# Transposing the second half of the adjacencies on VectorE in 32 by 32 blocks, in a graph network of four layers

## The chip, the cores and the metric

The kernel runs on one core of a Trainium2 chip. The metric is the device time of one execution in microseconds; the time before is the median of 3 runs, 270.73 us (270.42 to 270.77). Everything is float32.

## The reference

There are 16 graphs of 512 nodes with 64 features each, x of shape (16, 512, 64), and a dense weighted adjacency A per graph, (16, 512, 512). Four layers follow one another; each ends in a residual and a layer norm over the features.

```
x = layernorm(x + (A / clip(rowsum(A), 1)) @ x)                 # MEAN
x = layernorm(x + (A @ x) @ W1.T)                               # LINEAR
d = rowsum(A) ** -0.5;  L = I - d[:, None] * A * d[None, :]
P0, P1 = I, L;  P2 = 2 L P1 - P0;  P3 = 2 L P2 - P1
x = layernorm(x + sum_k (P_k @ x) @ W2[k] + b2)                 # CHEB0, CHEB1, CHEB2
x = layernorm(x + A @ (x @ W3) + b3)                            # CONV
```

Each graph goes through six products with its own A. The polynomial layer is computed as powers of the scaled adjacency, three products in a row (CHEB0 to CHEB2).

## The kernel before

**Tiling.** Two graphs make a pair q (0 to 7). The product of a pair is A times its features, laid out so that TensorE's stationary operand is a 128 by 64 piece of the features and the moving operand is A transposed, 128 partitions (a quarter of A's columns) by 512 (all of A's rows). A product (L411, matmuls at L436) is 8 matmuls into the bank pt: 4 quarters c times 2 graphs g, each graph on 64 of the output partitions. The result is the transposed product, [feature, node]. ScalarE copies it to pt_sb (L559), and TensorE folds it (L471): it turns it back into rows of nodes with four transposes (L443), or, for LINEAR and CONV, multiplies it by the layer's weights on the way (L457; the narrow form L452 in sections that have only such steps and no jobs). The fold goes to a bank of a ring of six.

**Jobs.** A arrives with its rows on the partitions: load b puts graph b in the buffer a_rows[b % A_BUFS], four rows to a partition. So A is transposed on the chip, in 64 jobs. Job n is quarter c of graph n // 4: TensorE transposes four blocks of 128 by 128 (every fourth column, L394) into one bank of the ring, and ScalarE (L551), or for two jobs of each eight of the first half VectorE (L659), copies the bank to at[q % AT_SLOTS], where all six products of the pair read it. The bank is counted by bank_filled, the copy by at_by_act or at_by_dve. Loads are issued on SyncE's queue, in the order in which they are written there; load b waits until TensorE has turned the last job of graph b - A_BUFS.

**Order.** Jobs 0 to 31 (pairs 0 to 3, EARLY) and the first three MEAN products run first, as the graphs arrive. Then come 23 sections, written out by hand. Section k has two products, then the mixes of CHEB2 steps (L495, L499), then the folds, with the jobs of JOBS_IN[k] between and behind them:

```
    [(MEAN, 3), (LINEAR, 0)], [(LINEAR, 1), (LINEAR, 2)],
    [(LINEAR, 3), (CHEB0, 0)], [(CHEB0, 1), (CHEB0, 2)],
    [(CHEB0, 3), (CHEB1, 0)], [(CHEB1, 1), (CHEB1, 2)],
    [(CHEB2, 0), (CHEB1, 3)], [(CHEB2, 1), (CHEB2, 2)],
    [(CHEB2, 3), (CONV, 0)], [(CONV, 1), (MEAN, 4)],
    [(CONV, 2), (MEAN, 5)], [(CONV, 3), (MEAN, 6)],
    [(MEAN, 7), (LINEAR, 4)], [(LINEAR, 5), (LINEAR, 6)],
```

Sections 12 to 22 go on with pairs 4 to 7 as sections 0 to 8 did with pairs 0 to 3, and end with the CONV steps. Every engine runs through the sections in the same order. VectorE's part of a section: the next power z for CHEB0 and CHEB1 (L725), or the scaling and residual (L677 to L702); then the sum of the squares that ScalarE has made (L707); then, when GpSimd has raised the variance to the power -0.5 (L828), the normalisation (L715), and z for LINEAR (L720). At the end of four of the sections it centres x of a later pair (L645, L652). Two operations of GpSimd per LINEAR and one per CHEB2 work on whole tiles (L835, L848). A store of pair q leaves on SyncE's queue after the normalisation of CONV.

Of the kernel before, what the change touches and what calls it, by code (L numbers as in the profile page):

```python
# [10 lines left out]
SLOTS = 4  # L11
AT_SLOTS = 6
A_BUFS = 4
LAST_SLOTS = 3
# [44 lines left out]


EARLY = 32
JOBS_IN = [4, 4, 2, 1, 1, 1, 1, 2, 5, 5, 4, 2] + [0] * 11
JOBS = [list(range(EARLY + sum(JOBS_IN[:k]), EARLY + sum(JOBS_IN[:k + 1]))) for k in range(len(SECTIONS))]
CENTRE_IN = {5: 4, 6: 5, 7: 6, 8: 7}


def uses_in(section, jobs):

    uses = [("mix", q) for s, q in section if s == CHEB2]
    for n, step in enumerate(fold_order(section)):  # L70
        uses += [("job", jobs[n])] if n < len(jobs) else []
        uses += [("x", step[1])] if step[0] == CHEB0 else []
        uses += [("sum", step[1]) if step[0] == CHEB2 else step]
    return uses + [("job", job) for job in jobs[len(section):]]

# [3 lines left out]
USES += [("job", job) for job in range(24, EARLY)] + [(MEAN, 2)]  # L79
for section, section_jobs in zip(SECTIONS, JOBS):  # L80
    USES += uses_in(section, section_jobs)


def resnorm_kernel(nc, x, adj, w1, w2, b2, w3, b3, out):
# [8 lines left out]

    a_view = adj.rearrange("b (p t) m -> b p t m", p=P)
    x_view = x.rearrange("(q g) (p t) f -> q p g (t f)", g=2, p=P)
    out_view = out.rearrange("(q g) (p t) f -> q p g (t f)", g=2, p=P)

    ctx = ExitStack()
    with ctx:  # L99
# [28 lines left out]
        rowsum = sb("rowsum", [P, cols])  # L128
        clipped = sb("clipped", [P, cols])
        inv_deg = sb("inv_deg", [P, cols])  # L130
# [21 lines left out]
        w_sum = sb("w_sum", [P, 8])  # L152
        w_tmp = sb("w_tmp", [P, 7, feat])

# [71 lines left out]
        def y_before(s, q):  # L226

            upto = NORM_STEPS[:NORM_STEPS.index((s, q))]
            return max((norm_count(*step) for step in upto if step[1] % 2 == q % 2), default=0)

        def fill_count(use):
            return USES.index(use) + 1
# [4 lines left out]
        def by_dve(job):  # L237
            return job < EARLY and job % rows in (2, 5)

# [96 lines left out]
        def _(sp):  # L336
            def load_a(b):
                if b >= A_BUFS:
                    last_job = (b - A_BUFS) * tiles + tiles - 1
                    sp.wait_ge(bank_filled, fill_count(("job", last_job)))  # L340
                sp.dma_start(a_rows[b % A_BUFS][:, :, :], a_view[b]).then_inc(a_loaded[b % A_BUFS], 16)

# [23 lines left out]
            load_a(7)  # L366
            for b in range(8, 14):
                load_a(b)
            load_x(4)
            load_x(5)  # L370
            load_x(6)
            load_a(14)
            load_x(7)
            load_a(15)
# [6 lines left out]
        def _(pe):  # L381
# [4 lines left out]
            def turn(job):  # L386
                q, g, c = place_of(job)
                b = 2 * q + g
                use = ("job", job)
                if c == 0:  # L390
                    pe.wait_ge(a_loaded[b % A_BUFS], 16 * (b // A_BUFS) + 16)
# [19 lines left out]
            def product(s, q):  # L411
# [4 lines left out]
                if s == MEAN:  # L416
                    pe.wait_ge(centred_done, q + 1)
                    pe.wait_ge(at_by_act, act_jobs(q * rows + rows - 1))
                    if q < SLOTS:
                        pe.wait_ge(at_by_dve, dve_jobs(q * rows + rows - 1))  # L420
                    source = centred[k]
# [105 lines left out]

            for section, jobs in zip(SECTIONS, JOBS):
                for step in section:
                    product(*step)  # L530
                for s, q in section:
                    if s == CHEB2:
                        mix(q)

                narrow = not jobs and all(step[0] in (LINEAR, CONV) for step in section)
                for n, step in enumerate(fold_order(section)):
                    if n < len(jobs):
                        turn(jobs[n])
                    fold(*step, narrow)
                for job in jobs[len(section):]:  # L540
                    turn(job)

        @block.scalar
        def _(act):
            def take_turned(job):
                q, g, c = place_of(job)
                use = ("job", job)
                act.wait_ge(bank_filled, fill_count(use))
                if q >= AT_SLOTS:
                    act.wait_ge(product_done, product_count(CONV, q - AT_SLOTS))  # L550
                nc.scalar.activation(at[q % AT_SLOTS][:, g, c, :], bank_of(use)[:, :], ACT.Copy)\  # L551
                    .then_inc(at_by_act, 1)
# [62 lines left out]

            for section, jobs in zip(SECTIONS, JOBS):
                order = fold_order(section)
# [5 lines left out]
                for s, q in section:  # L623
                    if s == CHEB2:
                        copy_sum(q)
                for n, step in enumerate(order):
                    if n < len(jobs):
                        take_turned(jobs[n])
                    if n > 0 and order[n - 1][0] in NORMS:
                        square_y(*order[n - 1])  # L630
                for job in jobs[len(section):]:
                    take_turned(job)
                if order[-1][0] in NORMS:
                    square_y(*order[-1])
                for step in section:
# [6 lines left out]
        def _(dve):  # L642
# [12 lines left out]
            def take_turned(job):  # L655
# [3 lines left out]
                nc.vector.tensor_copy(at[q % AT_SLOTS][:, g, c, :], bank_of(use)[:, :]).then_inc(at_by_dve, 1)  # L659

            def add_mean(q):

# [3 lines left out]
                sums = own[:, :].rearrange("p (t g f) -> p g t f", g=2, f=feat)[:, :, :, feat - 1]  # L666
                nc.vector.tensor_scalar(cols_of(clipped, q).rearrange("p (g t) -> p g t", g=2), sums, 1.0, None,
                                        ALU.max).then_inc(clip_done, 1)
# [3 lines left out]
                nc.vector.reciprocal(cols_of(inv_deg, q), cols_of(clipped, q)).then_inc(stats_done, 1)  # L672
                if y_before(MEAN, q):
# [105 lines left out]
            for n, section in enumerate(SECTIONS):  # L779
                order = fold_order(section)  # L780
                for step in order:
                    if step[0] in (CHEB0, CHEB1):
# [3 lines left out]
                    else:  # L786
                        add_residual(*step)
                for step in order:
                    if step[0] in NORMS:
                        sum_squares(*step)  # L790
                for step in order:
                    if step[0] in NORMS:
                        normalise(*step)
                if n in CENTRE_IN:
# [122 lines left out]
```

## Time and profile before

| | |
|---|---|
| median of 3 runs | 270.73 us |
| the profiled execution | 272.06 us |
| its span | 268.9 us |
| PE (TensorE matmul) busy | 256.2 us |
| DVE (VectorE) busy | 126.1 us |
| ACT (ScalarE) busy | 120.3 us |
| POOL (GpSimd) busy | 107.3 us |
| TensorE jobs, L394, busy | 33.0 us, 224 transposes |
| moved by DMA | 21.46 MB |

The span is the time from the first to the last instruction that the profile shows; the profiled execution's own time is 3.16 us longer. Times in rows are microseconds unless marked ns, and start times count from the start of the span. PE is TensorE's matmul, PEld its weight load, DVE VectorE, ACT ScalarE, POOL GpSimd, SP SyncE; a q behind a name is the engine's queue of instructions that issue. A mean duration of PE contains the overlap with its neighbours, since matmuls are pipelined.

### The profile page before, as it was taken

How to read it: one execution, taken by the hardware profiler on the slowest of the kernel's cores; microseconds unless marked ns; L12 is line 12 of the kernel's file. 1: busy time of each engine (PE TensorE's matmuls, PEld its weight loads, DVE VectorE, ACT ScalarE, POOL GpSimd, SP SyncE). 2: the span in 40 equal slices, each digit the busy share in tenths (PEclk: the TensorE clock that was granted, in tenths of full speed). 3: DMA queues.
4: the chain of work that ended last, by engine and by line, in shares of the span. 5: the costliest groups of instructions: out<-in, count | busy, mean ns of one | idle time of the engine just before them, and what ended most of it. 6: DMA issues, size and time to landing. Idle time of an engine off the chain costs nothing.

```text
span 268.9 us, 3762 instructions
## 1 busy us (share of the span) xinstructions
PE 256.2 (95%) x1441; PEld 126.7 (47%) x1441; DVE 126.1 (47%) x224; ACT 120.3 (45%) x210; POOL 107.3 (40%) x97
## 2 busy tenths in 40 slices
PE   7899999999999999999999999999999999999980
PEld 6675575463554344343754644443444333334430
DVE  0436893647520131536656546767521014165462
ACT  2453483451756663553625433222575453443220
POOL 1420696569530000407334272499820000425642
PEclk9999999999999999999999999999999999999997
DMA  7999962404120500012010110100000000000112
GB/s 234 399 363 391 339 238 111 157 10 149 39 74 6 195 0 0 4 38 121 0 39 2 39 39 2 41 0 0 2 0 0 0 2 0 0 2 0 39 39 78
DMA packets 7216, 21.46 MB, mean 80 GB/s; under 512 B 672, under 2 KB 4832, under 8 KB 5408
## 3 DMA queue, kind: packets, MB, share of 16 engines
q1 hardware_dynamic: 6944, 20.97, 21.5%
q0 software_dynamic: 256, 0.26, 0.5%
q8 instruction: 11, 0.18, 0.3%
q14 instruction: 5, 0.04, 0.1%
HBM read 19.14 MB, written 2.10 MB: 79 GB/s over the span
## 4 chain that ended last, share of the span: by engine, by line
PE 88%; DMA 3%; ACT 3%; issue 2%; POOL 1%; DVE 1%; SPq 1%; POOLq 1%
PE pt L436 61%; PE ring L394 10%; PE ring L443 5%; PE ring L457 4%; DMA a_rows<-in_adj_dram 3%; PE ring L499 3%; PE ring L495 3%; ACT at L551 2%; PE ring L467 1%; PE ring L452 1%; POOL rstd L828 1%; POOLq L99 1%; ACT pt_sb L581 0%; ACT pt_sb L559 0%; SPq L354 0%
## 5 line engine op out<-in xcount | busy, mean ns | idle before, releaser
L828 POOL TENSOR_TENSOR rstd<-var_eps,minus_half 128x8 f32<-128x8 f32 x32 | 52.1, 1642 | 140.2 <-DVE var_eps L707 140.2
L436 PE MATMUL pt<-at,z 128*64 128x512 f32 x384 | 85.4, 595 | 0.0
L559 ACT ACTIVATE pt_sb<-pt 128x512 f32<-128x512 f32 x40 | 23.9, 597 | 84.8 <-PE pt L436 84.7
L436 PE MATMUL pt<-at,xf 128*64 128x512 f32 x256 | 57.6, 595 | 0.0
L436 PEld LDWEIGHTS pt<-at,z 128*64 128x64 f32 x384 | 26.5, 137 | 50.0 <-issue 50.0
L715 DVE TENSOR_TENSOR xf<-y,rstd 128x512 f32<-128x512 f32 x32 | 25.8, 807 | 30.1 <-POOL rstd L828 30.1
L551 ACT ACTIVATE at<-ring 128x512 f32<-128x512 f32 x56 | 31.2, 596 | 14.9 <-PE ring L394 7.0
L725 DVE TENSOR_TENSOR z<-ring,inv_sum 128x512 f32<-128x512 f32 x16 | 10.8, 690 | 54.4 <-PE ring L443 54.4
L394 PEld LDWEIGHTS ring<-ident,a_rows 128*128 128x128 f32 x224 | 29.1, 209 | 12.2 <-issue 12.2
L436 PEld LDWEIGHTS pt<-at,xf 128*64 128x64 f32 x256 | 18.2, 137 | 31.8 <-issue 31.1
L394 PE MATMUL ring<-ident,a_rows 128*128 128x128 f32 x224 | 33.0, 290 | 0.0
L436 PE MATMUL pt<-at,centred 128*64 128x512 f32 x128 | 29.1, 595 | 2.3 <-ACT at L551 1.8
L585 ACT ACTIVATE square<-y 128x512 f32<-128x512 f32 x32 | 20.1, 629 | 23.1 <-DVE y L702 14.9
L707 DVE TENSOR_REDUCE var_eps<-square 128x8 f32<-128x520 f32 x32 | 21.9, 687 | 5.0 <-ACT square L585 4.4
L443 PE MATMUL ring<-ident,pt_sb 128*128 128x128 f32 x128 | 19.0, 276 | 0.3
L436 PEld LDWEIGHTS pt<-at,centred 128*64 128x64 f32 x128 | 9.8, 137 | 17.8 <-issue 17.8
L443 PEld LDWEIGHTS ring<-ident,pt_sb 128*128 128x128 f32 x128 | 14.6, 142 | 4.4 <-issue 3.2
L574 ACT ACTIVATE last_two<-pt 64x512 f32<-64x512 f32 x16 | 9.4, 590 | 10.2 <-PE pt L436 10.0
L820 POOL TENSOR_TENSOR d<-rowsum,minus_half 128x8 f32<-128x8 f32 x8 | 13.1, 1641 | 0.0
L457 PE MATMUL ring<-fold,pt_sb 128*128 128x128 f32 x88 | 11.9, 278 | 0.1
L848 POOL TENSOR_TENSOR z<-xf,b_sb 128x512 f32<-128x512 f32 x8 | 10.2, 1272 | 4.5 <-DVE xf L715 4.5
L457 PEld LDWEIGHTS ring<-fold,pt_sb 128*128 128x128 f32 x88 | 10.8, 193 | 2.0 <-issue 1.6
(72 smaller groups left out, 201.4 us busy)
## 6 DMA issues: line engine op xcount, KB each, us to landing
a_rows<-in_adj_dram SPq DMA_DIRECT2D x14, 1024.0 KB, 7.5
a_rows<-in_adj_dram SPq DMA_DIRECT2D x4, 512.0 KB, 5.8
centred<-in_x_dram SPq DMA_DIRECT2D x8, 256.0 KB, 5.3
out_dram<-xf SPq DMA_DIRECT2D x8, 256.0 KB, 2.1
w_sb<-in_L_gnn_weight_dram POOLq DMA_DIRECT2D x2, 64.0 KB, 6.6
b_sb<-in_L_gnn_bias_dram POOLq DMA_DIRECT2D x2, 32.0 KB, 7.6
w_rows<-in_L_gnn_W_dram POOLq DMA_DIRECT2D x2, 16.0 KB, 5.3
w_sb<-in_L_gnn_weight_dram POOLq DMA_DIRECT2D x2, 16.0 KB, 6.7
```

What stands on the lines that cost most here:

```text
L394: last = nc.tensor.transpose(bank_of(use)[:, t * P:(t + 1) * P], a_rows[b % A_BUFS][:, t, c:nodes:tiles], ident[:, :])
L436: last = nc.tensor.matmul(pt[n % 2][g * feat:(g + 1) * feat, :], source[:, g * tiles + c, :], at[q % AT_SLOTS][:, g, c, :], start=(c == 0) ...
L443: last = nc.tensor.transpose(to[:, t * P:(t + 1) * P], pt_sb[pt_of(s, q)][:, t * P:(t + 1) * P], ident[:, :])
L457: last = nc.tensor.matmul(to[:, t * P:(t + 1) * P], rows_t[:, t * P:(t + 1) * P], matrix[:, :], start=(t == 0), stop=(t == tiles - 1), ski ...
L551: nc.scalar.activation(at[q % AT_SLOTS][:, g, c, :], bank_of(use)[:, :], ACT.Copy)\
L559: nc.scalar.activation(pt_sb[n % 2][:, :], pt[n % 2][:, :], ACT.Copy).then_inc(pt_copied, 1)
L585: nc.scalar.activation(square[q % 2][:, :, 0:feat], y[q % 2][:, :, :], ACT.Square, scale=feat ** -0.5).then_inc(squared, 1)
L707: nc.vector.tensor_reduce(cols_of(var_eps, q), square[q % 2][:, :, :], AX.X, ALU.add)\
L715: nc.vector.tensor_tensor(xf[k][:, :, :], y[q % 2][:, :, :], by_row(rstd, q), ALU.mult)\
L725: nc.vector.tensor_tensor(graphs_of(z[q % SLOTS]), bank_graphs(bank_of((s, q))), by_graph(inv_sum, q), ALU.mult).then_inc(power_done, 1)
L820: nc.gpsimd.tensor_tensor(cols_of(d, q), cols_of(rowsum, q), minus_half[:, :], ALU.pow)\
L828: nc.gpsimd.tensor_tensor(cols_of(rstd, q), cols_of(var_eps, q), minus_half[:, :], ALU.pow)\
```

## The change

The jobs of the second half (32 to 63, pairs 4 to 7) leave TensorE, the ring and ScalarE. VectorE does each with one instruction, a transpose of every 32 by 32 block of a [128, 512] operand, from the load buffer straight to at. A block keeps its 32 partitions in such a transpose, so the load has to bring each block of A to the partitions in which its columns belong: partition group j (32 partitions) gets the columns 128j to 128j + 127 of all rows. Graphs 8 to 15 are therefore loaded by four transfers each, whose contiguous pieces are 128 elements (512 bytes) instead of four whole rows.

Along with it: the buffers of loads go from four to three, the slots of transposed pairs from six to seven; the scratch tile for the weights is placed in z[3], and the tile clipped is gone; JOBS_IN is new, and VectorE's jobs of a section stand at three places: one ahead of the sums of squares, two ahead of the normalisations, the rest behind them. The centrings of pairs 4 to 7 come one section earlier. A load of the second half waits for VectorE's count of jobs. Section 1 has no jobs now, so its folds take the narrow form. The order of loads on SyncE's queue is new.

```diff
-AT_SLOTS = 6
-A_BUFS = 4
+AT_SLOTS = 7
+A_BUFS = 3
...
-JOBS_IN = [4, 4, 2, 1, 1, 1, 1, 2, 5, 5, 4, 2] + [0] * 11
+JOBS_IN = [0, 0, 2, 6, 6, 6, 4, 0, 2, 3, 3] + [0] * 12
-CENTRE_IN = {5: 4, 6: 5, 7: 6, 8: 7}
+CENTRE_IN = {4: 4, 5: 5, 6: 6, 7: 7}
...
+    group = 32
+    groups = P // group
+    a_blocks = adj.rearrange("b (i r t) (j m) -> b j r t i m", i=groups, r=group, m=P)
...
-        w_tmp = sb("w_tmp", [P, 7, feat])
+        w_tmp = z[SLOTS - 1]
...
+        def load_count(b):
+            return sum(16 * (1 if n * tiles < EARLY else groups) for n in range(b % A_BUFS, b + 1, A_BUFS))
...
         def by_dve(job):
-            return job < EARLY and job % rows in (2, 5)
+            return job >= EARLY or job % rows in (2, 5)
...
             def load_a(b):
                 if b >= A_BUFS:
-                    last_job = (b - A_BUFS) * tiles + tiles - 1
-                    sp.wait_ge(bank_filled, fill_count(("job", last_job)))
-                sp.dma_start(a_rows[b % A_BUFS][:, :, :], a_view[b]).then_inc(a_loaded[b % A_BUFS], 16)
+                    before = b - A_BUFS
+                    if before * tiles < EARLY:
+                        sp.wait_ge(bank_filled, fill_count(("job", before * tiles + tiles - 1)))
+                    else:
+                        sp.wait_ge(at_by_dve, dve_jobs(before * tiles + tiles - 1))
+                to = a_rows[b % A_BUFS]
+                if b * tiles < EARLY:
+                    sp.dma_start(to[:, :, :], a_view[b]).then_inc(a_loaded[b % A_BUFS], 16)
+                    return
+                for j in range(groups):
+                    own = to[j * group:(j + 1) * group, :, :].rearrange("r t (i m) -> r t i m", m=P)
+                    sp.dma_start(own, a_blocks[b, j]).then_inc(a_loaded[b % A_BUFS], 16)
...
-            for b in range(8, 14):
+            for b in (8, 9, 10):
                 load_a(b)
             load_x(4)
+            load_a(11)
             load_x(5)
             load_x(6)
+            load_a(12)
+            load_x(7)
+            load_a(13)
             load_a(14)
-            load_x(7)
             load_a(15)
...
-                narrow = not jobs and all(step[0] in (LINEAR, CONV) for step in section)
-                for n, step in enumerate(fold_order(section)):
-                    if n < len(jobs):
-                        turn(jobs[n])
+                narrow = all(step[0] in (LINEAR, CONV) for step in section)
+                for step in fold_order(section):
                     fold(*step, narrow)
-                for job in jobs[len(section):]:
-                    turn(job)
...
+            def turn(job):
+                q, g, c = place_of(job)
+                b = 2 * q + g
+                dve.wait_ge(a_loaded[b % A_BUFS], load_count(b))
+                if q >= AT_SLOTS:
+                    dve.wait_ge(product_done, product_count(CONV, q - AT_SLOTS))
+                blocks = a_rows[b % A_BUFS][:, :, :].rearrange("p t (i m) -> p (t i) m", m=P)
+                nc.vector.transpose(at[q % AT_SLOTS][:, g, c, :].rearrange("p (k r) -> p k r", r=group),
+                                    blocks[:, :, c:P:tiles]).then_inc(at_by_dve, 1)
...
+                for job in jobs[:1]:
+                    turn(job)
+                for step in norms:
+                    sum_squares(*step)
+                for job in jobs[1:3]:
+                    turn(job)
+                for step in norms:
+                    normalise(*step)
+                for job in jobs[3:]:
+                    turn(job)
```

## Rows read from the trace of the kernel before

**Rows 1.** The page: busy time by engine, and the granted clock in 40 slices.
```profile
PE 256.2 (95%) x1441; PEld 126.7 (47%) x1441; DVE 126.1 (47%) x224; ACT 120.3 (45%) x210; POOL 107.3 (40%) x97
...
PEclk9999999999999999999999999999999999999997
```

**Rows 2.** The page: the chain that ended last, shares by engine.
```profile
PE 88%; DMA 3%; ACT 3%; issue 2%; POOL 1%; DVE 1%; SPq 1%; POOLq 1%
```

**Rows 3.** That chain in order of time, section 9: start, us, what.
```profile
131.87 7.02 PE pt L436 x32
138.88 0.68 PE ring L394 x4
139.56 0.89 PE ring L457 x8
140.46 0.48 PE ring L394 x4
140.94 0.44 PE ring L443 x4
141.38 1.45 PE ring L394 x12
```

**Rows 4.** The same chain: sections 0, 5, 12, 14 and 20.
```profile
38.00 7.09 PE pt L436 x32
...
87.86 7.02 PE pt L436 x32
...
163.14 7.10 PE pt L436 x32
...
170.26 0.61 ACT pt_sb L559
...
170.91 1.16 PE ring L457 x8
...
180.88 6.87 PE pt L436 x32
...
246.10 1.09 PE ring L457 x8
```

**Rows 5.** Groups by form: busy us, mean ns of one, idle before.
```profile
L659 DVE COPY at<-ring 128x512 f32<-128x512 f32 x8 | 5.5, 690 | 8.0 <-PE ring L394 6.3 <-PE ring L406 1.7
L394 PEld LDWEIGHTS ring<-ident,a_rows 128*128 128x128 f32 x224 | 29.1, 209 | 12.2 <-issue 12.2
L443 PEld LDWEIGHTS ring<-ident,pt_sb 128*128 128x128 f32 x128 | 14.6, 142 | 4.4 <-issue 3.2 <-ACT pt_sb L581 0.7 <-ACT pt_sb L559 0.3
```

**Rows 6.** VectorE's timeline: start, us, operation, [idle before].
```profile
64.75 1.65 DVE L720 TENSOR_TENSOR z<-xf,d 128x512 f32<-128x512 f32 x1
...
87.46 1.29 DVE L725 TENSOR_TENSOR z<-ring,inv_sum 128x512 f32<-128x512 f32 x2 [7.88 <-PE ring L443]
...
140.50 0.69 DVE L702 TENSOR_TENSOR y<-ring,z 128x512 f32<-128x512 f32 x1 [2.06 <-PE ring L457]
...
148.07 0.69 DVE L715 TENSOR_TENSOR xf<-y,rstd 128x512 f32<-128x512 f32 x1 [0.91 <-POOL rstd L828]
...
176.61 0.69 DVE L715 TENSOR_TENSOR xf<-y,rstd 128x512 f32<-128x512 f32 x1 [1.08 <-POOL rstd L828]
```

**Rows 7.** Windows: length, busy by engine, clock, share of 16 DMA engines, GB/s.
```profile
8.00:12.00 4.00, 3.02 (x24) 2.63 (x22) 1.84 (x3) 2.01 (x5) 1.69 (x3) 1.00 1.01 405
...
69.00:72.00 3.00, 3.00 (x18) 1.12 (x18) 1.29 (x2) 2.90 (x6) 1.18 (x1) 1.00 0.31 87
...
131.87:142.82 10.95, 10.95 (x66) 6.02 (x68) 6.50 (x14) 4.88 (x10) 4.52 (x3) 1.00 0.07 24
```

**Rows 8.** Loads of the first half: an issue, landing times, and TensorE's chain.
```profile
18.09 0.33 SPq L341 DMA_DIRECT2D a_rows<-in_adj_dram  x1
...
DMA to landing us min/median/max: 4.7/7.5/12.7
...
24.37 4.04 PE ring L394 x32
```

More of the change, by code:

```diff
@@ L61, with uses_in @@
 EARLY = 32
-JOBS_IN = [4, 4, 2, 1, 1, 1, 1, 2, 5, 5, 4, 2] + [0] * 11
+JOBS_IN = [0, 0, 2, 6, 6, 6, 4, 0, 2, 3, 3] + [0] * 12
 JOBS = [list(range(EARLY + sum(JOBS_IN[:k]), EARLY + sum(JOBS_IN[:k + 1]))) for k in range(len(SECTIONS))]
-CENTRE_IN = {5: 4, 6: 5, 7: 6, 8: 7}
-def uses_in(section, jobs):
+CENTRE_IN = {4: 4, 5: 5, 6: 6, 7: 7}
+def uses_in(section):
     uses = [("mix", q) for s, q in section if s == CHEB2]
-    for n, step in enumerate(fold_order(section)):
-        uses += [("job", jobs[n])] if n < len(jobs) else []
+    for step in fold_order(section):
         uses += [("x", step[1])] if step[0] == CHEB0 else []
         uses += [("sum", step[1]) if step[0] == CHEB2 else step]
-    return uses + [("job", job) for job in jobs[len(section):]]
+    return uses
 USES = [("job", job) for job in range(16)] + [(MEAN, 0)]
@@ L79 @@
 USES += [("job", job) for job in range(24, EARLY)] + [(MEAN, 2)]
-for section, section_jobs in zip(SECTIONS, JOBS):
-    USES += uses_in(section, section_jobs)
+for section in SECTIONS:
+    USES += uses_in(section)
 def resnorm_kernel(nc, x, adj, w1, w2, b2, w3, b3, out):
@@ L128, in resnorm_kernel @@
         rowsum = sb("rowsum", [P, cols])
-        clipped = sb("clipped", [P, cols])
         inv_deg = sb("inv_deg", [P, cols])
@@ L390, in turn @@
                 if c == 0:
-                    pe.wait_ge(a_loaded[b % A_BUFS], 16 * (b // A_BUFS) + 16)
+                    pe.wait_ge(a_loaded[b % A_BUFS], load_count(b))
                 wait_taken(pe, use)
@@ L417, in product @@
                     pe.wait_ge(centred_done, q + 1)
-                    pe.wait_ge(at_by_act, act_jobs(q * rows + rows - 1))
                     if q < SLOTS:
-                        pe.wait_ge(at_by_dve, dve_jobs(q * rows + rows - 1))
+                        pe.wait_ge(at_by_act, act_jobs(q * rows + rows - 1))
+                    pe.wait_ge(at_by_dve, dve_jobs(q * rows + rows - 1))
                     source = centred[k]
@@ L526, in _ @@
             fold(MEAN, 2)
-            for section, jobs in zip(SECTIONS, JOBS):
+            for section in SECTIONS:
                 for step in section:
@@ L533, in _ @@
                         mix(q)
-                narrow = not jobs and all(step[0] in (LINEAR, CONV) for step in section)
-                for n, step in enumerate(fold_order(section)):
-                    if n < len(jobs):
-                        turn(jobs[n])
+                narrow = all(step[0] in (LINEAR, CONV) for step in section)
+                for step in fold_order(section):
                     fold(*step, narrow)
-                for job in jobs[len(section):]:
-                    turn(job)
         @block.scalar
@@ L548, in take_turned @@
                 act.wait_ge(bank_filled, fill_count(use))
-                if q >= AT_SLOTS:
-                    act.wait_ge(product_done, product_count(CONV, q - AT_SLOTS))
                 nc.scalar.activation(at[q % AT_SLOTS][:, g, c, :], bank_of(use)[:, :], ACT.Copy)\
@@ L614, in _ @@
             square_y(MEAN, 2)
-            for section, jobs in zip(SECTIONS, JOBS):
+            for section in SECTIONS:
                 order = fold_order(section)
@@ L625, in _ @@
                         copy_sum(q)
[L626 to L634, printed above, removed]
+                for step in order:
+                    if step[0] in NORMS:
+                        square_y(*step)
                 for step in section:
@@ L666, in add_mean @@
                 sums = own[:, :].rearrange("p (t g f) -> p g t f", g=2, f=feat)[:, :, :, feat - 1]
-                nc.vector.tensor_scalar(cols_of(clipped, q).rearrange("p (g t) -> p g t", g=2), sums, 1.0, None,
+                nc.vector.tensor_scalar(cols_of(inv_deg, q).rearrange("p (g t) -> p g t", g=2), sums, 1.0, None,
                                         ALU.max).then_inc(clip_done, 1)
@@ L671, in add_mean @@
                 dve.wait_ge(clip_done, q + 1)
-                nc.vector.reciprocal(cols_of(inv_deg, q), cols_of(clipped, q)).then_inc(stats_done, 1)
+                nc.vector.reciprocal(cols_of(inv_deg, q), cols_of(inv_deg, q)).then_inc(stats_done, 1)
                 if y_before(MEAN, q):
@@ L780, in _ @@
                 order = fold_order(section)
+                jobs = JOBS[n]
+                norms = [step for step in order if step[0] in NORMS]
                 for step in order:
@@ L787, in _ @@
                         add_residual(*step)
[L788 to L793, printed above, removed]
+                for job in jobs[:1]:
[8 more added lines that the diff above has]
+                    turn(job)
                 if n in CENTRE_IN:
```

## The prediction

> **What bounds the kernel now.** I read the engine shares first, then the chain that ended last, then its pieces in order of time. TensorE (PE) is busy 95% of the 268.9 us span at an undiminished granted clock [rows 1], and it holds 88% of the chain [rows 2]. From 38 us on, the chain is one row of PE work: each section of the order is two products (7.02 us), then the folds and the jobs. Section 9 is shown: the first job costs 0.68 us, one between folds 0.48, three together 1.45, and nothing waits [rows 3]. So PE time taken out of these sections is span taken out, as long as no other engine or load becomes late.
>
> VectorE is the engine that receives the work. It is 47% busy [rows 1], but unevenly: in sections 4 and 5 it does two power products and has waited 7.88 us for them [rows 6]; in section 9 it works from 140.50 to 148.76 us with 0.91 us as one of few pauses [rows 6], out of a section of 10.95 us (7.02 + 0.68 + 0.89 + 0.48 + 0.44 + 1.45 = 10.96 by its pieces) [rows 3].
>
> **What goes from PE.** The 32 jobs of the second half (4 transposes each) are in sections 0 to 11. At 0.48 us each that is 15.4 us; with the 0.20 us that the first job after two products costs more, 12 times, it is 17.8 us. That is the most the removal can give, because that first job also covers something: the first fold needs the ScalarE copy of the product. The kernel holds its own control for this: sections 12 to 20 have the same nine pairs of steps as sections 0 to 8, with pairs 4 to 7 in the place of 0 to 3, and no jobs. In section 12 the fold of the second product waits for the copy (0.61 us), and the fold itself takes 1.16 us instead of 0.89 [rows 3, 4]. So I take the time of each new section from its twin instead of subtracting jobs:
> - sections 0 to 8 now: 131.87 - 38.00 = 93.87 us; twins 12 to 20: they end with the last fold of section 20 at 246.10 + 1.09 + 0.44 = 247.63, so 247.63 - 163.14 = 84.49 us [rows 3, 4]. Gain 9.38 us.
> - sections 9 to 11 (a CONV or a job-carrying MEAN, no twin): now 163.14 - 131.87 = 31.27 us. New: products 7.02, a first fold with weights 1.09 as in section 20 [rows 4], a second fold 0.44 [rows 3], 8.55 us, three times 25.65. Gain 5.62 us.
>
> Section 1 becomes narrow as its twin is, so that is in the sum. The total is 15.0 us: span 268.9 - 15.0 = 253.9 us. The profiled execution took 272.06 us in all, 3.16 outside its span; the median of the runs is 270.73. By the same 15.0 the profiled time becomes 257.1 and the median 255.7 us.
>
> In the new order sections 3 to 9 start at 64.6, 73.5, 82.0, 90.3, 100.4, 112.2 and 122.5 us (the twins' starts less 163.14 - 38.00 = 125.14; for section 9 it is 38.00 + 84.49).
>
> **ScalarE** loses 32 copies of a bank. None of it is on the chain except the wait for the last jobs before section 12, which is in the 31.27 us. I count no more for it.
>
> **What VectorE gains: 32 transposes of 128x512, call one T.** No row of before shows one. The nearest is the VectorE copy of the same shape, 0.690 us; reductions and products of this size are within 0.02 of it [rows 5]. Below: 0.6 us, because nothing suggests less than one pass over 512 elements. Above: the source is every fourth element; the PE weight load of such a source takes 209 ns against 142 contiguous, 1.47 times [rows 5], so 1.0 us; and an operation with two sources in SBUF beside GpSimd took 1.65 us [rows 6], as an outer bound. I take 0.75.
>
> The Trainium skill speaks against the change here: "SBUF — State Buffer", Specifications (TRN2), says SBUF is read in lines of 16 bytes and that going to a new line each time costs. By that rule alone T would be somewhere above the copy's, and up to the limit of 1.54 below the sum stays 255.7. The strided weight load agrees with it in direction. Its "VectorE: DVE Perf Modes", The three transpose paths, has 311 ns for 128x128 in two-byte elements; four times that is an estimate of 1.24 us, with which the sum would be the same 255.7, as the next paragraph's limit is above it.
>
> Where T lies beside PE:
> - Sections 3, 4, 5 get 6 jobs each. VectorE is through with the powers (87.46 + 1.29) 0.9 us after the next section's start at 87.86 [rows 4, 6], so its queue begins at 74.4. Up to the point where PE needs it again, the queue holds 18T, the powers of sections 4 and 5 (1.29 each) and of section 6 (0.69), two centrings (two operations each, about as long as the copy: 1.35), and for CHEB2 of pair 0 two additions, the sum of squares and the normalisation (0.69 each, 2.8) and 3T more: 74.4 + 8.8 + 21T. It is needed by CONV of pair 0, the second product of section 8, at 112.2 + 3.5 = 115.7. That holds up to T = 1.54 us. At 0.75 it leaves 16 us. The power for CHEB2 of pair 1 in section 7 (74.4 + 1.3 + 1.35 + 1.3 + 12T against 100.4) holds to T = 1.8.
> - Sections 9 and 10 get 3 jobs each. VectorE's series there is now 8.26 us [rows 6] against a new period of 8.55. One turn stands ahead of the sums, in full; two stand ahead of the normalisations, where the waits for GpSimd's power are (0.91 us before the second [rows 6], about as much before the first), nearly hidden. So 9.0 us against 8.55: half a microsecond late per section, one in all. What waits for it is LINEAR three sections on, and the normalised MEAN of pair 7 is ready at 177.3 us for a product at 180.9, 3.6 us before it [rows 4, 6]. Cost 0; without that cover, 1 us.
>
> **The loads.** Graphs 8 to 15 come in pieces of 512 bytes, 2048 pieces and four transfers a graph, on SP's queue in the order load 11, x 5, x 6, load 12, x 7, load 13. Below: bytes alone, 1.05 MB at 405 GB/s, 2.6 us [rows 7]. Above: the x loads are in pieces of 1 KB; in the window with one of them, 0.31 x 3 us x 16 engines for 261 KB is 58 ns a piece [rows 7]; at 58 for half the bytes a graph takes 7.4 us. I take 5. The tight one is graph 11: issued when job 35 is turned (75.9), four issues and landing (2 us more than the bytes, as the shortest landing, 4.7 us [rows 8], against 2.6) give 84.5 to 87; job 44 wants it at about 86. That is a microsecond of VectorE's 16. Every load being L long, graph 13 lands at 79.4 + 3L and is wanted by 111: nothing is lost up to L = 10.5 us.
>
> **Three buffers instead of four, in the first half.** Load n now waits for graph n - 3 instead of n - 4. The 16 engines are full at 405 GB/s by then (share 1.01 [rows 7]), so loads 3 and 4, which are issued behind others that are still running, land as before. Load 5 is issued at the time at which load 6 was, 18.1 us [rows 8]; the shortest landing is 4.7 us [rows 8], so 23; PE turns its graph at 24.37 + 2.0 = 26.4 [rows 8]. 3 us of slack; loads 6 and 7 have more than 3 too. Cost 0; between 0 and 3 us if transfers are late.
>
> The scratch that moves into z and the dropped tile change no order: 0.
>
> **The rivals.**
> - *VectorE becomes the bound in part*: T between 1.54 and 2.0. At 1.65 it is 21 x 0.11 = 2.3 us at section 8, and in sections 9 and 10 VectorE's 6.5 us of work [rows 7] and 3T against 8.55, 2 x 2.9 less the 3.6 of slack of pair 7's MEAN, 2.2 us more: 260 us. For it: the strided source, and the stretched rows beside GpSimd; against it: those stretched rows have two SBUF sources, a transpose has one.
> - *The other side, slower*: the transpose takes several times as long as a copy. Break-even is where the loss is 15: at T = 2.0 it is 21 x 0.46 + 4.3 = 14, so about three times the copy's row. At four times (2.76 us) the queue into section 8 is 25.6 us late and sections 9 and 10 add about 12: 293 us. For it is only that no row shows the operation; the VectorE row of this shape is 0.69 us [rows 5] and only those beside GpSimd are longer.
> - *Loads are late*: L over 10.5 us. At 15 us, twice the 1 KB price, 3 x 4.5 = 13.5 us: 269 us, no change. For it: four times the transfers, each to 32 partitions only. Against: the engines are idle for two thirds of the time around such a load [rows 7].
> - *The first half loses*: load 5 or 6 late by 1 to 3 us: 257 to 259 us.
>
> **Chances.** Forecast (255.7, own range 254 to 257.5) 0.80; VectorE in part 0.05; loads late 0.04; first half 0.05; slower 0.06. The low end of the range is the full 17.8 us with no gap before folds, 253.0; the high end 260.5 takes in VectorE in part and the first half, and leaves out the late loads and the slower case. 0.2% is about what a measurement of this kernel tells from no change: faster by more 0.92, within it 0.02, slower 0.06.
>
> **What would show it.** 32 transposes in the by-form groups at 0.6 to 1.0 us; the chain still a row of PE pieces from 38 us, now with "pt_sb" copies of 0.6 us in sections 0, 5 and 6; section 12's start at 148.1 instead of 163.1; the pieces after it unchanged; VectorE's longest idle in sections 3 to 5 gone from 7.9 to about 2 to 3 us; PE waits for "a_rows" none. It is wrong if the chain shows VectorE's powers or transposes ahead of products of sections 6 to 9, if a transpose waits for its load for more than some microseconds, or if PE waits for a graph before 38 us.

## The result, and the profile after

The median went from 270.65 us (four runs, 270.42 to 270.77) to 255.50 us (four runs, 255.44 to 255.62): a ratio of 0.9443, 95% interval 0.943 to 0.9457. The prediction said 255.7. The profiled execution took 255.54 us, its span 253.6 us.

The page of the kernel after, engine shares, granted clock and chain, which answers to [rows 1, 2]:

```profile
PE 241.3 (95%) x1329; PEld 111.1 (44%) x1329; DVE 156.0 (62%) x256; ACT 103.3 (41%) x178; POOL 107.4 (42%) x97
...
PEclk9999999999999999999999999999999999999996
...
PE 89%; ACT 4%; issue 2%; DMA 2%; POOL 1%; DVE 1%; POOLq 1%
```

PE lost 14.9 us of busy time and is still the chain, with the same 95%. VectorE gained 29.9 us of busy time and has 1% of the chain. The span fell by 15.3 us, about what PE's work fell by.

The chain in order of time (start, us, what), kernel after: the starts of sections 0, 1, 5, 6, 7, 9, 10 and 12, two of the copies that PE waits for, a mix in section 7, and a fold of section 20. It answers to [rows 3, 4].

```profile
37.83 7.10 PE pt L457 x32
44.93 0.02 issue
44.96 0.61 ACT pt_sb L574
...
46.77 7.02 PE pt L457 x32
...
81.79 7.04 PE pt L457 x32
88.83 0.02 issue
88.86 0.61 ACT pt_sb L574
...
90.16 7.02 PE pt L457 x32
...
100.25 7.02 PE pt L457 x32
...
108.13 0.86 PE ring L520 x4
...
122.31 7.02 PE pt L457 x32
129.33 1.09 PE ring L478 x8
130.42 0.44 PE ring L464 x4
130.86 7.02 PE pt L457 x32
...
147.94 7.04 PE pt L457 x32
...
230.84 1.09 PE ring L478 x8
```

Section 0 starts at 37.83 (before 38.00), section 12 at 147.94 (before 163.14). The twelve sections between take 110.11 us against 125.14: 15.03 us. Sections 0 to 8 are 84.48 us of it (the twins gave 84.49), sections 9 to 11 are 25.63 (forecast 25.65). Section 9 is 8.55 us and has exactly the pieces that were put together for it, 7.02, 1.09 and 0.44. From section 12's start to the end of the span it is 105.66 us, before 105.76. The rest of the 15.3 us of span is this 0.1 and 0.17 us ahead of section 0.

The transposes and the copy of the same shape, groups by form (busy us, mean ns of one, idle before), kernel after:

```profile
L678 DVE STREAM_TRANSPOSE at<-a_rows 128x512 f32<-128x512 f32 x32 | 34.0, 1109 | 0.0
...
L668 DVE COPY at<-ring 128x512 f32<-128x512 f32 x8 | 5.5, 690 | 8.3 <-PE ring L415 6.6 <-PE ring L427 1.7
```

A transpose took 1.11 us, 1.61 times the copy. The 32 never waited: the idle time ahead of them is 0.0, so no load was late.

VectorE's timeline in sections 3 to 6 and at the end of section 10, kernel after; it answers to [rows 6]:

```profile
72.48 0.69 DVE L745 TENSOR_TENSOR z<-ring,inv_sum 128x512 f32<-128x512 f32 x1 [2.50 <-PE ring L464]
...
81.39 1.29 DVE L745 TENSOR_TENSOR z<-ring,inv_sum 128x512 f32<-128x512 f32 x2 [1.25 <-PE ring L464]
82.60 6.15 DVE L678 STREAM_TRANSPOSE at<-a_rows 128x512 f32<-128x512 f32 x6
...
89.96 1.28 DVE L745 TENSOR_TENSOR z<-ring,inv_sum 128x512 f32<-128x512 f32 x2
...
105.34 0.65 DVE L735 TENSOR_TENSOR xf<-y,rstd 128x512 f32<-128x512 f32 x1
...
144.98 2.12 DVE L678 STREAM_TRANSPOSE at<-a_rows 128x512 f32<-128x512 f32 x2
```

The pause of 7.88 us ahead of section 4's powers is down to 1.25 us, and ahead of section 5's (89.96) there is none; ahead of section 3's first it is 2.50 us. Two readings matter below. First, the last transpose (job 63) ends at 147.10, and the product that reads it starts at 147.94: 0.8 us. Second, the normalisation of CHEB2 of pair 0 ends at 105.99.

### The profile page after: what moved, and what is told of

The parts are those of the page before. It is cut to its first block, busy times and chain, and to the rows that moved or that the text cites. A ratio compares the mean times of both kernels' runs of the same rounds, so it can differ in the third digit from the quotient of the medians.

```text
span 253.6 us, 3546 instructions
## 1 busy us (share of the span) xinstructions
PE 241.3 (95%) x1329; PEld 111.1 (44%) x1329; DVE 156.0 (62%) x256; ACT 103.3 (41%) x178; POOL 107.4 (42%) x97
## 4 chain that ended last, share of the span: by engine, by line
PE 89%; ACT 4%; issue 2%; DMA 2%; POOL 1%; DVE 1%; POOLq 1%
PE pt L457 65%; PE ring L464 5%; PE ring L415 4%; PE ring L478 4%; PE ring L520 3%; PE ring L516 3%; PE ring L473 2%; PE ring L427 2%; PE ring L488 2%; DMA a_rows<-in_adj_dram 2%; ACT at L566 1%; POOL rstd L855 1%; ACT pt_sb L596 1%; ACT pt_sb L574 1%; POOLq L104 1%
## 5 line engine op out<-in xcount | busy, mean ns | idle before, releaser
L678 DVE STREAM_TRANSPOSE at<-a_rows 128x512 f32<-128x512 f32 x32 | 34.0, 1109 | 0.0
L464 PE MATMUL ring<-ident,pt_sb 128*128 128x128 f32 x128 | 19.7, 279 | 0.7
L566 ACT ACTIVATE at<-ring 128x512 f32<-128x512 f32 x24 | 12.9, 597 | 8.3 <-PE ring L427 6.6
L589 ACT ACTIVATE last_two<-pt 64x512 f32<-64x512 f32 x16 | 9.5, 591 | 10.7 <-PE pt L457 10.5
L415 PEld LDWEIGHTS ring<-ident,a_rows 128*128 128x128 f32 x96 | 11.8, 209 | 2.4 <-issue 2.4
L415 PE MATMUL ring<-ident,a_rows 128*128 128x128 f32 x96 | 12.3, 287 | 0.0
L478 PEld LDWEIGHTS ring<-fold,pt_sb 128*128 128x128 f32 x72 | 8.7, 191 | 6.4 <-issue 5.7
```

Source lines behind the costliest of these rows:

```text
L464: last = nc.tensor.transpose(to[:, t * P:(t + 1) * P], pt_sb[pt_of(s, q)][:, t * P:(t + 1) * P], ident[:, :])
L478: last = nc.tensor.matmul(to[:, t * P:(t + 1) * P], rows_t[:, t * P:(t + 1) * P], matrix[:, :], start=(t == 0), stop=(t == tiles - 1), ski ...
L678: nc.vector.transpose(at[q % AT_SLOTS][:, g, c, :].rearrange("p (k r) -> p k r", r=group), blocks[:, :, c:P:tiles]).then_inc(at_by_dve, 1)
```

## The experiments

Each is an edit of the kernel after, but for the one that starts from the kernel before. Times are medians of four or more runs; the comparison is always with the kernel before on the same chip.

**Contiguous source.**

```diff
-                                    blocks[:, :, c:P:tiles]).then_inc(at_by_dve, 1)
+                                    blocks[:, :, c * group:(c + 1) * group]).then_inc(at_by_dve, 1)
```

> Each transpose reads 32 consecutive elements a block in place of every fourth one, so the adjacencies used in the second half are permuted wrongly; the amount of work is the same. In the changed kernel a transpose took 1.11 us (about 1.03 from start to start), above the 0.6 to 1.0 of the prediction. Theory A, the stride of 16 bytes costs: a transpose now takes 0.69 us like the copy, from start to start about 0.62. Theory B, the transpose itself costs that much for four-byte elements: it stays at 1.11. On the time both expect the same: VectorE's work is hidden, so 255.5 us, within 0.3. If instead VectorE's transposes are partly on the path, A gives up to several us less.

Measured: 255.63 us, ratio 0.9446 (0.9413 to 0.9479). Groups by form, this kernel:

```profile
L678 DVE STREAM_TRANSPOSE at<-a_rows 128x512 f32<-128x512 f32 x32 | 20.4, 681 | 0.0
```

Theory A is right. The transpose as such costs what the copy costs; 0.43 us of the 1.11 is the step of four elements in the source. And the 13.6 us (34.0 less 20.4) that the step costs VectorE in all are worth nothing in time: VectorE is hidden at T = 1.11. The Trainium skill ("SBUF — State Buffer", Specifications (TRN2)) has SBUF read in lines of 16 bytes, with a penalty for each move to a new line; four float32 elements are 16 bytes, and the 1.63 times seen here agree.

**Every second job transposed twice**, and **every job transposed twice** (the second with the condition always true).

```diff
+                out = at[q % AT_SLOTS][:, g, c, :].rearrange("p (k r) -> p k r", r=group)
+                if job % 2:
+                    nc.vector.transpose(out, blocks[:, :, c:P:tiles]).then_inc(first_done, 1)
+                    dve.wait_ge(first_done, sum(1 for j in range(EARLY, job + 1) if j % 2 or False))
+                nc.vector.transpose(out, blocks[:, :, c:P:tiles]).then_inc(at_by_dve, 1)
```

> Every second job of the second half is transposed twice, so a job takes about 1.55 us of VectorE on average. Theory (VectorE hidden up to a limit of T = 1.54 us): the queue into section 8 is just at its limit, sections 9 and 10 are 2.6 us over their period each less 3.6 of slack; 255.5 to 257.5 us. Rival (VectorE's load does not matter, only the share of PE does): 255.5. Rival (each added VectorE microsecond in sections 3 to 10 is paid): 16 x 1.05 = 17 us more, 272.

> Every job of the second half is transposed twice, about 2.1 us of VectorE a job. Theory (limit 1.54 us): the normalisation of CHEB2 of pair 0 ends at about 106.0 + 21 x 1.05 less the pauses that are there now (2), 126, against the 115.6 at which PE wants it, 10 to 11 us late; sections 9 and 10 add 3 to 5; together 14, 269 to 270 us, about the time before the change. Rival (never binding): 255.5. Rival (every added microsecond is paid): 32 x 1.1 = 35 us more, 290.

Measured: 266.82 us (ratio 0.9843, 0.9802 to 0.9883), and 283.16 us (1.0447, 1.0409 to 1.0486). So 11.3 us for 16 more transposes and 27.7 for 32: far more than the theory gave, 0 to 2 and 14. A transpose and the start of the next are 1.03 us apart (six in 6.15 us), so a job takes about 1.55 us of VectorE on average in the first and 2.06 in the second. VectorE does become the bound above some T, but that T is under the 1.54 us of the prediction. The trace of the first of the two shows where. TensorE's, ScalarE's and VectorE's timelines around section 7:

```profile
107.59 1.03 PE L517 MATMUL ring<-first_two,fold_first 128*64 128x512 f32 x4
113.22 1.97 PE L521 MATMUL ring<-last_two,fold_last 128*64 128x512 f32 x4 [4.59 <-ACT last_two L590]
```

```profile
110.13 0.63 ACT L601 ACTIVATE square<-y 128x512 f32<-128x512 f32 x1 [10.09 <-DVE y L726]
...
111.96 2.44 ACT L590 ACTIVATE last_two<-pt 64x512 f32<-64x512 f32 x4
```

```profile
109.41 0.69 DVE L726 TENSOR_TENSOR y<-y,xf 128x512 f32<-128x512 f32 x1
```

The mix in section 7 wants the product that ScalarE stacks (L590). That product was ready at about 104, but ScalarE works in order, and in front of the stacking stands the square of CHEB2 of pair 0 (section 6), which waits 10.09 us for VectorE's y. TensorE waits 4.59 us for an operation that reads nothing of what the transposes or that square make. In the kernel after the same square starts much earlier:

```profile
101.74 0.63 ACT L600 ACTIVATE square<-y 128x512 f32<-128x512 f32 x1 [2.20 <-DVE y L722]
```

There the mix runs at 108.13. Here it follows the start of the square by 3.09 us (113.22 less 110.13), so in the kernel after the square could start some 3.3 us later, at 105.0, before TensorE waits. With the doubled jobs it starts 8.4 us later, 0.5 of it because this execution was late before section 0 already; what is left over the 3.3 is the wait of 4.6 us.

Then comes a second price. Windows of this kernel (length, busy by engine, granted clock, share of the DMA engines, GB/s):

```profile
104.00:108.00 4.00, 4.00 (x20) 1.29 (x18) 3.92 (x6) 0.00 (x0) 0.00 (x0) 1.00 0.76 136
108.00:113.30 5.30, 0.71 (x6) 0.09 (x4) 5.23 (x8) 3.07 (x6) 1.54 (x1) 0.80 1.01 198
113.30:116.00 2.70, 2.70 (x8) 0.85 (x10) 2.70 (x4) 1.67 (x3) 0.66 (x2) 0.50 0.02 2
116.00:119.50 3.50, 3.38 (x16) 1.14 (x12) 3.24 (x6) 0.60 (x1) 0.72 (x1) 0.71 0.00 0
```

The granted clock falls to 0.50, the lower of its two levels (1.2 of 2.4 GHz), while TensorE stands still: a mean of 0.80 over 5.3 us is 2.1 us at the lower level, so since about 111.2. It stays there to 116 and, as 0.71 over the next 3.5 us is another 2.0 us, until 118.0, which is 4.8 us after the pause. The four matmuls of the mix take 1.97 us where they took 1.03 ahead of the pause. The Trainium skill ("TensorE: Matmul & The Clock Gate", Part 1) says that an array left idle falls to half its rate, and the trace agrees. Something alike happens at section 12, where the product waits 2.46 us for job 63; the clock is lower only from 0.9 us after the product's start (a mean of 0.62 from 158.0 to 162.5), and the two products take 8.80 us, not 7.04:

```profile
158.07 8.80 PE pt L458 x32
```

The profiled execution, with a span 11.9 us above that of the kernel after, can be added up: section 7 is 7.2 us longer (4.6 of waiting, 2.6 of slower matmuls), section 12's start is 2.5 later still, section 12 is 1.7 longer, and 0.5 lies ahead of section 0.

With every job doubled TensorE waits longer in the same two places (4.8 us for the transpose), and in a third:

```profile
PE ring L521 <- ACT last_two L590: 10.1, 1, 10.1
...
PE pt L458 <- DVE z L749: 3.2, 1, 3.2
```

The wait of 3.2 us is for VectorE's power z ahead of section 7's products. The prediction had this one, with a limit of T = 1.8 us.

**The two places apart.** Jobs 32 to 55 twice if odd, then only jobs 57, 59, 61 and 63. The edit is that of every second job, with this condition; the second kernel has job >= 56 in it.

```diff
+        def twice(job):
+            return job % 2 == 1 and job < 56
...
+                if twice(job):
```

> As the run with every second job transposed twice, but only for jobs 32 to 55 (12 more transposes, in sections 2 to 6); those of pair 7 once. Theory: in that run the first loss lay in section 7, where ScalarE, in order behind the square of CHEB2 of pair 0, could not stack the product that TensorE's mix wants, 4.6 us of waiting, and after it the granted clock was at half for some us. That part alone is here: 255.5 + 4.6 + 2.5 = 262.6 us. Rival (the limit of the prediction, 1.54 us at CONV of pair 0 in section 8, and the rest of the loss in sections 9 to 12): 255.5 to 256.5.

> Only jobs 57, 59, 61 and 63 are transposed twice (4 more transposes in sections 8 to 10). Theory: the product MEAN of pair 7, first of section 12, wants job 63. In the changed kernel that job ends at about 147.1 us and the product starts at 147.9, 0.8 us after it. Four more transposes of 1.05 less the pauses there (about 1) put it 2.5 us late, and the product after that pause runs 1.8 us long as in the other run: 259.8 us. Rival (the prediction's: what waits first is the normalised MEAN of pair 7, with 3.6 us of slack): 255.5 to 256.

Measured: 262.46 us (ratio 0.9691, 0.9671 to 0.9711) and 258.74 us (0.9557, 0.9527 to 0.9588). Less 255.5 that is 7.0 and 3.2 us, of 11.3 for both together. Waits of TensorE (us in total, times, longest), the first kernel and then the second:

```profile
PE ring L524 <- ACT last_two L593: 4.5, 1, 4.5
```

```profile
PE pt L461 <- DVE at L686: 2.4, 1, 2.4
```

Both waits are where the theory had them, and both rivals, which were the prediction's own limits, have fallen. The sizes fit less well than the totals. The first kernel came to 262.46 where 262.6 was expected, of it 2.5 us for slower matmuls; in its profiled execution section 7 was 4.5 us longer by the wait and 1.6 by slower matmuls, and section 0 began 0.4 late. The second was expected at 259.8 and came to 258.74. Its runs lie at 257.8, 257.9, 259.6 and 259.8; the profiled one is of the lower pair, and shows the wait of 2.4 us and no fall of the clock behind it. That the higher pair had the slower products is likely by the size of the step (1.8), but was not seen.

**Whole rows, one transfer a graph.**

```diff
-            return sum(16 * (1 if n * tiles < EARLY else groups) for n in range(b % A_BUFS, b + 1, A_BUFS))
+            return sum(16 for n in range(b % A_BUFS, b + 1, A_BUFS))
...
-                if b * tiles < EARLY:
+                if True:
                     sp.dma_start(to[:, :, :], a_view[b]).then_inc(a_loaded[b % A_BUFS], 16)
                     return
```

> Graphs 8 to 15 are loaded as whole rows in one transfer each, as before the change, so what VectorE transposes is not the adjacency in its right blocks; all else as in the changed kernel. Theory (the pieces of 512 bytes and four transfers are hidden): 255.5 us within 0.3, a transpose unchanged at 1.11 us, the share of the DMA engines in the windows of these loads about half. Rival (the loads cost something, or slow the transposes): faster by 0.5 us or more, or a shorter transpose.

Measured: 255.59 us, ratio 0.9435 (0.9407 to 0.9463), a transpose 1.11 us. What VectorE transposes is not the adjacency in its right blocks here; the work is the same. The loads of the change cost no time.

**Pieces of 256 bytes, eight transfers a graph.**

```diff
-            return sum(16 * (1 if n * tiles < EARLY else groups) for n in range(b % A_BUFS, b + 1, A_BUFS))
+            return sum(16 * (1 if n * tiles < EARLY else 2 * groups) for n in range(b % A_BUFS, b + 1, A_BUFS))
...
-                    sp.dma_start(own, a_blocks[b, j]).then_inc(a_loaded[b % A_BUFS], 16)
+                    for h in (slice(0, P // 2), slice(P // 2, P)):
+                        sp.dma_start(own[:, :, :, h], a_blocks[b, j][:, :, :, h]).then_inc(a_loaded[b % A_BUFS], 16)
```

> Graphs 8 to 15 arrive in 4096 pieces of 256 bytes and eight transfers each, in the same places as in the changed kernel. The trace of the changed kernel gives 45 ns of an engine for a piece of 512 bytes. If a piece of 256 costs 35 to 45 ns, a graph takes 9 to 11.5 us, about at the limit of 10.5 us that the prediction worked out: 255.5 to 259 us, with the first waits of a transpose for its load in sections 4 to 6. Rival (loads have far more slack than that): 255.5 and no wait longer than 1 us. Rival (the piece size is what binds): over 260.

Measured: 255.81 us, ratio 0.9443 (0.9422 to 0.9464), and no transpose waited. The time is the one that the second reading gave, but the slack of 10.5 us a graph was not tried: the loads did not get as slow as was expected. The kernel after, then this kernel, then the one with whole rows; the last two numbers are the DMA engines' share and GB/s:

```profile
92.00:100.00 8.00, 7.89 (x42) 2.84 (x37) 7.03 (x10) 2.45 (x5) 0.00 (x0) 1.00 1.22 209
```

```profile
92.00:100.00 8.00, 7.89 (x39) 2.68 (x36) 7.04 (x10) 2.75 (x5) 0.00 (x0) 1.00 1.10 199
100.00:108.00 8.00, 8.00 (x40) 2.95 (x42) 7.84 (x12) 3.35 (x6) 2.93 (x2) 1.00 1.15 178
```

```profile
92.00:100.00 8.00, 7.89 (x41) 2.84 (x38) 7.03 (x10) 2.50 (x5) 0.00 (x0) 1.00 0.57 180
```

At 178 GB/s, the slowest of these, a graph of 1.05 MB takes 5.9 us. It also corrects the price I had put on a piece: twice as many pieces of half the size move 5 to 15% less, not half. So the number of pieces is not the main reason that these transfers take about 1.8 times the engine time of whole rows for the same bytes (a share of 1.22 for 209 GB/s against 0.57 for 180). That each goes to 32 partitions only is what the two kinds have in common; it was not tried by itself.

**The buffers alone**, from the kernel before: three load buffers, seven slots, the scratch tile in z[3], clipped gone.

```diff
-AT_SLOTS = 6
-A_BUFS = 4
+AT_SLOTS = 7
+A_BUFS = 3
...
-        w_tmp = sb("w_tmp", [P, 7, feat])
+        w_tmp = z[SLOTS - 1]
```

> The kernel before with only the buffers of the change: three load buffers, seven slots of transposed pairs, the scratch tile in z[3], no separate clipped tile. The jobs stay on TensorE. Theory: 270.65 us, within 0.3 of the kernel before, loads 5, 6 and 7 landing before they are wanted. Rival (three buffers cost the first half or the later loads): 271 to 273, with PE waiting for a load. Rival (part of the gain came from the buffers): below 270.

Measured: 270.68 us, ratio 0.9995 (0.998 to 1.001), ten runs. Neither cost nor gain.

**A filler where the first job stood.**

```diff
+                if SECTIONS.index(section) < 12:
...
+                    wait_taken(pe, use)
+                    for t in range(tiles):
+                        nc.tensor.transpose(bank_of(use)[:, t * P:(t + 1) * P], ident[:, :], ident[:, :])
                 for step in fold_order(section):
                     fold(*step, narrow)
```

The two lines left out set use to the bank of the section's first fold.

> The changed kernel with four transposes of the identity (contiguous, about 0.44 us, 0.15 more right after products) put ahead of the first fold of sections 0 to 11, into the bank that this fold overwrites. Theory (the job that stood there before covered the wait for ScalarE's copy, and that is why 32 jobs gave 15.0 and not 17.8 us): sections 0, 5, 6 and 7, where PE waits 0.67 us, get only 0.1 us longer each, the other eight 0.44: 3.9 us more, 259.4. Rival (the waits of 0.67 us come from something else, each section pays the whole): 12 x 0.44 = 5.3 us more, 260.8, and the waits stay.

Measured: 259.70 us, ratio 0.9598 (0.9572 to 0.9625), 4.2 us more. The chain of this kernel in section 5, to be held beside 88.83 and 88.86 above:

```profile
84.16 7.02 PE pt L457 x32
91.17 0.59 PE ring L562 x4
91.76 0.87 PE ring L464 x8
```

The wait for the copy is gone, and the section is 8.48 us, 0.1 more than the 8.37 it has with the wait. Sections 0 to 11 take 114.04 us, 3.93 more than without filler. That is the theory's 3.9: the first job of a section did cover the copy. It is not the whole of the 2.8 us between the 17.8 us of removed work and the 15.0 of gain. By the two chains the four sections with a wait (0, 5, 6 and 7) keep 2.0 us more than their jobs' absence would leave, and the other eight 1.1 us: the first operation after two products takes 0.15 to 0.2 us more than a later one, job or fold (in section 9 the fold is 1.09 us now and was 0.89 behind a job). The 0.20 us that the prediction took off with each first job stays, for the most part, with the fold that is now first. And 0.3 us come back in section 11, which no longer waits for the last copy.

**The last graph of the first half on VectorE too**, with LINEAR of pair 0 ahead of MEAN of pair 3; then the same with CHEB0 of pair 0 ahead of LINEAR of pair 3 in section 2.

```diff
-    [(MEAN, 3), (LINEAR, 0)], [(LINEAR, 1), (LINEAR, 2)],
-    [(LINEAR, 3), (CHEB0, 0)], [(CHEB0, 1), (CHEB0, 2)],
+    [(LINEAR, 0), (MEAN, 3)], [(LINEAR, 1), (LINEAR, 2)],
+    [(CHEB0, 0), (LINEAR, 3)], [(CHEB0, 1), (CHEB0, 2)],
...
-EARLY = 32
+EARLY = 28
...
-            for job in range(24, 32):
+            for job in range(24, EARLY):
...
-            take_turned(29)
+            turn(28)
+            turn(29)
             sum_squares(MEAN, 1)
+            turn(30)
+            turn(31)
```

The diff is that of the second kernel; the first keeps the line with LINEAR of pair 3.

> The changed kernel with the last graph of the first half (jobs 28 to 31) also loaded in blocks and transposed by VectorE, and with LINEAR of pair 0 ahead of MEAN of pair 3 in section 0, so that the transposes have 3.5 us more. PE has 2 us less to do before section 0 and no longer waits 2.8 us in part for ScalarE's copies there. If graph 7 lands by 34.5 us and VectorE's four transposes end by 39: LINEAR of pair 0 starts at about 35.5 instead of 37.8 us, 253.2 us. Rival (the load of graph 7 in pieces of 512 bytes lands too late, or VectorE, nearly full from 28 to 40 us, is late for sections 0 to 2): PE waits for it and the gain is gone, 255 to 257 us.

> As the run in which VectorE transposes the last graph of the first half, and CHEB0 of pair 0 ahead of LINEAR of pair 3 in section 2. In that run TensorE waited in section 2 for the normalised MEAN of pair 3, until 55.9 us; z of pair 0 was there at 54.2. Theory: section 2 starts at 54.3 instead of 56.0 us, so 1.7 us less than 256.3, 254.6. Rival (VectorE, 3.5 us later than in the changed kernel, holds up the next section instead): 255.5 or more.

Measured: 256.33 us (ratio 0.9473, 0.9446 to 0.9501) and 254.85 us (0.9415, 0.9402 to 0.9427). The rival was right for the first: VectorE is nearly full from 28 to 40 us, and what it does later there TensorE waits for: 1.4 us in section 0 for a transpose, and in section 2 for a normalisation until 55.9 us. The second step gave 1.5 of the 1.7 us expected.

**Only the order in section 0.**

```diff
-    [(MEAN, 3), (LINEAR, 0)], [(LINEAR, 1), (LINEAR, 2)],
+    [(LINEAR, 0), (MEAN, 3)], [(LINEAR, 1), (LINEAR, 2)],
```

> The changed kernel with only LINEAR of pair 0 ahead of MEAN of pair 3 in section 0, all jobs of the first half as they are. MEAN of pair 3 waits for ScalarE's last four copies (until 37.8 us), LINEAR of pair 0 does not and TensorE is through with its folds at about 37.3. Theory: 0.3 to 0.5 us less, 255.1. Rival (MEAN of pair 3 folded one step later delays LINEAR of pair 3 in section 2): 255.5 to 257.

Measured: 254.84 us, ratio 0.9412 (0.9399 to 0.9425). It is as fast as the version before (254.85) with much less in it, 0.7 us under the kernel after, so moving the last graph of the first half to VectorE has bought nothing beyond the order. The chain of this kernel from the last jobs of the first half on:

```profile
33.34 4.04 PE ring L415 x32
37.38 0.44 PE ring L464 x4
37.81 7.02 PE pt L457 x32
44.83 1.09 PE ring L478 x8
45.92 0.44 PE ring L464 x4
46.35 7.02 PE pt L457 x32
```

Its first half ran 0.5 us late in this execution (33.34, in the kernel after 32.83), yet section 0 starts at the same time, as nothing waits for ScalarE's copies; and section 0 is 8.54 us, not 8.94, because LINEAR's fold, the first now, lies over the copy of MEAN's product. The expectation had the first of these and not the second.

## Why the prediction was right, and where it was not

- **PE bounds, and the twins price the sections.** Right: 15.0 us forecast and 15.03 measured, and both of its parts to 0.02 us. The 17.8 us were called the most that the removal can give because the first job covers a copy; that is about 2.0 us of the difference, and 1.1 is the longer first operation, which the twins contain too.
- **T.** Mis-sized: 0.75 taken, 0.6 to 1.0 as bounds, 1.11 measured. The contiguous source gives 0.68, so the estimate from the copy's row was right for the transpose and the step of the source was under-priced: 1.47 times was taken as the upper bound from a weight load, 1.63 is what it costs VectorE.
- **Where T would begin to cost.** Wrong. The prediction had "needed by CONV of pair 0" and a limit of 1.54 us, and in sections 9 and 10 a slack of 3.6 us by the normalised MEAN of pair 7. It looked for the product that reads what VectorE makes. It missed an engine in order between the two: ScalarE, blocked at a square, holds back the stacking for section 7's mix. And it missed the nearest reader of all, MEAN of pair 7, which wants job 63 itself. With about 1.55 us on average the loss was 11.3 us, where the prediction's rule gives about 2. The room of the kernel after is 0.8 us at job 63 and some 3.3 us at the square. The price of a T in between was also short of the slower matmuls after each pause. So that a T of 1.11, above the stated bound of 1.0, cost nothing was in part luck: the prediction had not worked out the 0.8 us.
- **The slower rival's break-even**, T of about 2.0 us: at 2.06 the kernel took 283 us, and a line between the two runs (266.8 at 1.55, 283.2 at 2.06) crosses 270.65 at about 1.7. Its price of 293 us for T = 2.76 adds 12 us for sections 9 and 10 without the 3.6 us of slack that the other two prices subtract; with it they are 9 us, and the time 290. The forecast of the time did not hang on this.
- **The loads.** Right that they are hidden, and 5 us a graph agrees with 1.05 MB at 209 GB/s, 5.0. The reason given, the price of a piece, is not in the main what sets it. The limit of 10.5 us a graph stays untried.
- **Three buffers.** Right: 0. The earlier centrings, the new order of loads and the places of VectorE's jobs were not tried by themselves.
- **What would show it.** The copies in sections 0, 5 and 6 are there, and one in section 7 that was not named. VectorE's longest idle in sections 3 to 5 is 2.50 us, ahead of section 3's first power, as forecast (2 to 3); ahead of section 4's it is 1.25 us.

## What to carry to other kernels

Where a kernel repeats a series of steps with and without the work that is to be moved, the second series prices the first, waits included; here it was right to 0.03 us. Before moving work to an idle engine, look at each engine that runs in order behind it, not only at who reads its results: the first loss came from a third engine that stood at a wait. Look also for the reader that wants the very last of the moved work. And when the bounding engine does pause, count more than the pause, since TensorE can come back at half its clock.

## What the runs showed of the hardware

- A VectorE transpose of 128x512 float32 in blocks of 32 took 0.68 us from contiguous elements and 1.11 us from every fourth.
- Transfers of 256 KB into 32 partitions moved 209 GB/s with pieces of 512 bytes at a share of the DMA engines of 1.22, and half as large ones with pieces of 256 bytes moved 199 GB/s at 1.10 and 178 at 1.15; whole rows into 128 partitions moved 180 GB/s at a share of only 0.57. The issue of such a transfer on SyncE took longer too:

```profile
L359 SPq DMA_DIRECT2D a_rows<-in_adj_dram x32: 578/648/2312, 28.3 to 100.8; - x32
...
L355 SPq DMA_DIRECT2D a_rows<-in_adj_dram x6: 327/328/461, 3.2 to 26.3; - x6
```

The three numbers are ns, least, median and most, of the kernel after; the second row is the load of a whole graph in one transfer.
- In a pause of TensorE of 4.59 us the granted clock fell to 0.50 and stayed there for 4.8 us after it; in one of 4.53 us, in the kernel with jobs 32 to 55, it stayed for 2.8 us after. A pause of 2.46 us was followed by the lower clock in one kernel, and one of 2.4 us was not in another.
